# Two spare decay tiles in SBUF for a fused Mamba and mixture-of-experts kernel

## The diff under test

Two tiles `dA_spare0` and `dA_spare1` of 128 x 512 are added in SBUF. `AHEAD` names ten units; in each of them ScalarE makes one or two decays more of the next unit before the unit's other work, and these, 14 of a chunk's 128, go to the spare tiles. The other 114 go round the three PSUM banks as before. The scans read whichever tile it is.

```diff
-DA_BANK = [i % DBANKS for i in range(TILES - 2)] + [0, 1]
+SPARES = 2
+AHEAD = {0: 1, 4: 1, 5: 2, 6: 1, 9: 2, 11: 1, 12: 1, 13: 2, 21: 2, 29: 1}
...
+def decay_slots():
+
+    spare = {NG * (un + 2) - 1 + n: DBANKS + n for un, ahead in AHEAD.items() for n in range(ahead)}
+    assert (TILES - len(spare)) % DBANKS == 0
+    slots, turn = [], 0
+    for i in range(TILES):
+        slots.append(spare[i] if i in spare else turn % DBANKS)
+        turn += i not in spare
+    return slots
+
+
+DA_SLOT = decay_slots()
...
+        dA += [sb(f"dA_spare{i}", [P, T]) for i in range(SPARES)]
...
-                    while DA_BANK[before] != DA_BANK[i]:
+                    while DA_SLOT[before % TILES] != DA_SLOT[i] and before > i - DBANKS - 2 * SPARES:
                         before -= 1
                     act.wait_ge(scan_done, SCAN0 + TILES * c + before + 1)
-                    act.activation(dA[DA_BANK[i]][:, :], rep[:, un // UG % 2, jj, 0, :], ACT.Exp,
+                    act.activation(dA[DA_SLOT[i]][:, :], rep[:, un // UG % 2, jj, 0, :], ACT.Exp,
...
-                        pu, nxt, nun = UNITS * k + un, c + (un + 1) // UNITS, (un + 1) % UNITS
-                        decay(c, NG * un + DBANKS, NG - DBANKS)
-                        decay(nxt, NG * nun, DBANKS)
+                        pu = UNITS * k + un
+                        first = NG * un + DBANKS + AHEAD.get(un - 1, 0)
+                        end = NG * (un + 1) + DBANKS + AHEAD.get(un, 0)
+                        decay(c, first, min(end, TILES) - first)
+                        decay(c + 1, 0, max(end - TILES, 0))
                         keep_last(cc, pu)
...
-                    dve.tensor_tensor_scan(s, dA[DA_BANK[i]][:, :], s, h[:, k, i:i + 1], ALU.mult,
+                    dve.tensor_tensor_scan(s, dA[DA_SLOT[i]][:, :], s, h[:, k, i:i + 1], ALU.mult,
```

## The program it belongs to

```python
delta = jax.nn.softplus(delta + delta_bias[None, :, None])
dA = jnp.exp(jnp.einsum('bdl,dn->lbdn', delta, A))
dBu = jnp.einsum('bdl,bnl->lbdn', delta * u, B)
...
h = dA_t * h + dBu_t
y = jnp.einsum('bdn,bn->bd', h, C_t)
...
h = jax.nn.gelu(tokens @ W1.T + B1, approximate=False)
o = h @ W2.T + B2
```

## Baseline

| quantity | value |
|---|---|
| time, median of three runs | 4488.6 us (4473.14 to 4488.85) |
| profiled execution | 4488.56 us |
| its span | 4486.7 us |
| mean granted TensorE clock | 0.903 |
| TensorE (PE) busy | 3794.1 us (85%) |
| VectorE (DVE) busy | 3718.7 us (83%) |
| GpSimd (POOL) busy | 3626.6 us (81%) |
| ScalarE (ACT) busy | 3105.1 us (69%) |

### Profiler output for the unedited kernel

The page is one execution under the profiler, slowest core; times in us unless marked ns, Lnnn a source line. Parts: engine busy times, 40 slices in busy tenths (PEclk is TensorE's granted clock), DMA queues, the critical chain, the costliest instruction groups (busy, mean ns, idle before and its releaser), DMA issues.

```text
span 4486.7 us, 54534 instructions
## 1 busy us (share of the span) xinstructions
PE 3794.1 (85%) x13386; PEld 1904.3 (42%) x13386; DVE 3718.7 (83%) x4111; ACT 3105.1 (69%) x4810; POOL 3626.6 (81%) x1676
## 2 busy tenths in 40 slices
PE   4888888888888888889888888888878888888877
PEld 2444344444444344444444434444434444444444
DVE  5798888989898898989889898988989898898800
ACT  4777767677777767777676777777677676767633
POOL 3888888988889888988889888888889888897700
PEclk8999998999899998998899889998889898998988
DMA  5354444535444454544545354453535345363411
GB/s 128 100 135 108 119 118 117 142 103 135 104 124 120 121 134 111 135 107 109 125 117 146 99 133 109 114 133 103 147 104 143 96 119 129 102 150 99 119 47 47
DMA packets 210634, 521.90 MB, mean 116 GB/s; under 512 B 45914, under 2 KB 73186, under 8 KB 210116
## 3 DMA queue, kind: packets, MB, share of 16 engines
q1 hardware_dynamic: 210244, 517.63, 45.5%
HBM read 235.26 MB, written 11.67 MB: 55 GB/s over the span
## 4 chain that ended last, share of the span: by engine, by line
PE 45%; DVE 22%; issue 17%; ACT 11%; DMA 1%; SPq 1%; DVEq 1%; POOL 1%; ACTq 0%; POOLq 0%
PE bank L477 14%; PE bank L468 14%; DVE ring L847 12%; PE ybank L443 5%; PE bank L489 3%; PE bank L415 2%; DVE ring L830 2%; PE bank L407 2%; DVE bank L809 2%; ACT g L696 2%; ACT dA L681 2%; DVE acc L875 2%; PE bank L453 1%; PE bank L424 1%; ACT g L691 1%
## 5 line engine op out<-in xcount | busy, mean ns | idle before, releaser
L847 DVE TENSOR_TENSOR_SCAN ring<-dA,h,ring 128x512 f32<-128x512 f32 x2048 | 2484.6, 1264 | 460.8 <-ACT dA L681 436.1
L1055 POOL TENSOR_TENSOR ring<-ring,BC 128x1024 f32<-128x1024 f32 x1024 | 2217.2, 2182 | 514.8 <-DVE ring L847 514.3
L681 ACT ACTIVATE dA<-rep,Asc 128x512 f32<-128x512 f32 x2051 | 1364.5, 686 | 641.7 <-DVE ring L847 586.3
L1043 POOL TENSOR_TENSOR ring<-rep,BC 128x2048 f32<-128x2048 f32 x289 | 1309.7, 4532 | 73.2 <-DMA rep<-dd 55.8
L477 PE MATMUL bank<-w2b,g 128*128 128x256 f32 x4288 | 1142.8, 427 | 165.8 <-ACT g L696 140.8
L468 PE MATMUL bank<-tT,w1b 128*128 128x512 f32 x2208 | 1126.6, 653 | 159.7 <-DVE u L812 57.7
L477 PEld LDWEIGHTS bank<-w2b,g 128*128 128x128 f32 x4288 | 907.8, 217 | 498.9 <-issue 347.7
L468 PEld LDWEIGHTS bank<-tT,w1b 128*128 128x128 f32 x2208 | 425.8, 205 | 839.1 <-issue 652.9
L443 PE MATMUL ybank<-ring,sel 128*32 128x512 f32 x4096 | 609.9, 642 | 98.8 <-DVE zs L856 59.3
L691 ACT ACTIVATE g<-bank,b 128x512 f32<-128x512 f32 x536 | 356.4, 683 | 404.7 <-PE bank L468 403.2
L830 DVE TENSOR_TENSOR ring<-rep,bank 128x2048 f32<-128x2048 f32 x225 | 508.7, 2261 | 21.5 <-DMA rep<-dd 21.5
(11 more groups left out here) (117 smaller groups left out, 2301.1 us busy)
## 6 DMA issues: line engine op xcount, KB each, us to landing
rep<-dd SPq DMA_DIRECT2D x2064, 128.0 KB, 2.3
w1b<-in_w SPq DMA_DIRECT2D x138, 512.0 KB, 4.1
w2b<-in_w SPq DMA_DIRECT2D x138, 512.0 KB, 3.5
BC<-bc_rows SPq DMA_DIRECT2D x268, 256.0 KB, 7.4
xln<-in_x SPq DMA_DIRECT2D x18, 512.0 KB, 6.0
out<-acc SPq DMA_DIRECT2D x18, 512.0 KB, 5.6
x<-in_x SPq DMA_DIRECT2D x17, 512.0 KB, 6.8
bc_rows<-dbl SPq DMA_DIRECT2D x17, 128.0 KB, 2.3
```

The source lines that it names most:

```text
L681: act.activation(dA[DA_BANK[i]][:, :], rep[:, un // UG % 2, jj, 0, :], ACT.Exp, scale=Asc[:, a:a + 1]).then_inc(dA_done, 1)
L847: dve.tensor_tensor_scan(s, dA[DA_BANK[i]][:, :], s, h[:, k, i:i + 1], ALU.mult, ALU.add).then_inc(scan_done, 1)
L1043: pool.tensor_tensor(states(pu, 0, N4), rep[:, un // UG % 2, :, 1, :], row, ALU.mult).then_inc(b_pool, 1)
L1055: pool.tensor_tensor(products(pu, 2 * half, 2), states(pu, 2 * half, 2), row, ALU.mult).then_inc(hc_done, 1)
```

## Expected

VectorE was taken as nearest its limit, a chunk at about 260 us; 24 us of waits minus 18 us of holds, less new waits, left about 3 us a chunk, 48 us: 4440 us, range 4330 to 4540 us.

## On the chip

The edit saved 1.7% of the run time.

The kernel took 4407.1 us (4399.3 to 4417.6, four runs) against 4485.0 us before on the same chip; the ratio is 0.9832 with a 95% interval from 0.9802 to 0.9862. That is 78 us faster.

What follows compares the result with a forecast made beforehand.

Steps and rivals of the forecast that it cites:

- VectorE's wait for the decays is what the change acts on: VectorE's scans at ten places a chunk: spare decays made before ScalarE's bursts take away about 24 of 27 us of waits.
- A scan with both inputs in SBUF waits for GpSimd's running product: Each of 14 scans of a spare a chunk is held until GpSimd's product ends, 1.3 us each, 18 us a chunk.
- A few us a chunk come back as new waits, about 3: Of the 6 us a chunk left, new waits take a few, leaving about 3 us a chunk, 48 us.
- If all waits went at no cost, 320 us would be to gain: Upper bound: 16 x 20 us if all went, as GpSimd, PE and VectorE are all busy over 80% of the span.
- GpSimd's slack pays for the products that a scan holds up: GpSimd's next product waits while a scan of a spare runs; its slack of 514.8 us, 32 us a chunk, covers that.
- The way to slower, a second spare that waits out a whole product: Where two spares follow each other: 2 us for each of 14, 28 against 24 us, about 4550 us; slower 0.25.

## Looking back

### Why the prediction was right in its direction, and where it missed

The main cause of the measured 78 us: making 14 decays of a chunk ahead of ScalarE's bursts of other work is worth 205 us, and about 130 us of that is given back because the scans of these decays read two SBUF tensors and are held by GpSimd's products. With the early decays kept and these scans reading a PSUM bank in place of the spare tiles the kernel took 4277.2 us, with the SBUF tiles but the old order 4551.2 us, with both 4407.1 us, with neither about 4485 us. In what follows a scan of a spare is a scan that reads its decay from one of the two SBUF tiles, and the hold is what it takes longer than a scan that reads PSUM.

- *VectorE's wait for the decays is what the change acts on.* Right, and a little less than forecast. The prediction took 24 us of waits a chunk away; measured were 351 us in all, 22 us a chunk, as the wait fell from 436.1 to 84.7 us.
- *A scan with both inputs in SBUF waits for GpSimd's running product.* Right, and read from a small comparison that took 2.22 us in place of 225 ns. The rest of a product that such a scan waits out was estimated at 1.3 us, 18 us a chunk. The trace has 1.30 us on the mean of the 224 scans, but the hold is 1.14 us, 16 us a chunk, as they took 2402 ns in place of 1264 ns: a held scan ends 1.08 us after the product and not 1.26 us.
- *A few us a chunk come back as new waits, about 3.* Right in size: the scans wait 351 us less for decays, but VectorE's whole idle time fell by 310 us only, so 41 us came back, 2.6 us a chunk. That 48 us were forecast and 78 us measured lies in the hold and the waits taken away. VectorE's busy time rose by 232 us, 14.5 us a chunk against the 18 us of the sum, since the scans of spares took 255 us more and the rest of its busy time was 23 us less. The sum with the measured terms is 351 - 41 - 232 = 78 us.
- *If all waits went at no cost, 320 us would be to gain.* Too high. With the early decays and no hold the scans' wait fell by 338 us and the time by 205 us, since VectorE's additions of the experts' output then waited 279.8 us for TensorE in place of 197.4 us, and some smaller waits grew. By the same measure the 255 us of longer scans cost 130 us only: a held scan in part uses up time in which VectorE would have waited for another engine, as it stood idle for 458 us with the hold and for 564 us without it. So the 3 us of new waits came true only because the hold filled the time in which more would have come back, 134 us (338 - 204) without it. The prediction did not foresee this, and that its sum came so near is in part luck.
- *GpSimd's slack pays for the products that a scan holds up.* The sums agree: its products grew by 128 us, and its wait for scans fell by 229 us, from 514.3 to 285.4 us. No run tries it alone.
- *The way to slower, a second spare that waits out a whole product at 2 us a scan.* The wait happened, but not at each of the 14 scans, for which the prediction counted it: only four of them are second ones. At two of these four places the scan took 3.1 us, a hold of 1.8 to 1.9 us, at one 1.27 us, with no hold, and at one it changed from chunk to chunk; first and second scans of spares took 2.40 and 2.39 us on the mean. With three of the four second spares dropped the kernel took 4420.8 us, no faster than with them. Together these three cost 49 us of scan time and save 41 us of waiting.

### What to carry to other kernels

Before a buffer is moved from PSUM to SBUF to get one more of it, count the SBUF inputs of its reader: here a VectorE scan that then had two of them waited for GpSimd's running product, and took 2402 ns in place of 1264 ns. Look in the trace for an instruction of that kind that is there already; one tiny comparison that ended with GpSimd's product, after 2.22 us in place of 225 ns, told of the hold here. And an extra buffer pays only together with an order that uses it ahead of the burst: the same tiles without it made this kernel 1.5% slower.

### What the runs showed of the hardware

A VectorE scan of 128x512 with both tensors in SBUF waited for the GpSimd product that ran when it started: in the trace of the changed kernel all 175 scans that found over 0.3 us of a product left ended 1.07 to 1.09 us after its end, and the 23 that found none running took 1.26 us, as a scan that reads PSUM does. So the size of the hold depends on how far GpSimd has work in hand: the same 224 scans took 1588 ns on the mean where VectorE had waited before them and 126 of them started under a product, and 2402 ns where 201 did. The hold goes both ways: GpSimd's 48 products with B that started under such a scan took 5.48 us in place of 4.53 us, and 95 of those with C took 3.10 us in place of 2.18 us. That removing one wait made the price of the next resource rise I had expected, but not so far, from 0.32 to 1.14 us a scan.
